# A Perceiver layer on eight cores: heads in pairs in 64-row halves, keys in two fp32r parts, maxima read over two banks

## The chip, the cores and the metric

The kernel is one program on the 8 cores of one Trainium2 chip. Every batch of four has two cores, and each core writes its own 128 rows of the output. The metric is the device time in microseconds (us) of the slowest core. In each core TensorE (PE) multiplies into PSUM, which has eight banks of 512 f32 columns; VectorE (DVE), ScalarE (ACT) and GpSimd (POOL) work on PSUM and SBUF; SyncE (SP) issues DMAs. The engines wait for each other by semaphores.

## The reference

B = 4, T = 256 queries, S = 4096 context rows, D = 256, 16 heads of 16, no row masked.

```python
x = x + xattn(layernorm(x), ctx, mask, Wq, bq, Wkv, bkv, Wout, bout, 16)   # softmax(q k^T / 4) v, Wout
x = x + decay_attn(layernorm(x), Wq, Wk, Wv, Wo, gates)                    # S = r S + (1 - r) v k^T; y = q S
x = x + ffn(layernorm(x))                                                  # top 2 of 8 experts and a shared one
```

The change is in the first line, cross attention: 256 queries a core against all 4096 keys, in each head.

## The kernel before, in words

**Front.** The context comes in 8 chunks of 512 columns (`ctx_raw`). ScalarE rounds a chunk to fp32r (`ctx_high`, L673), VectorE makes what is left (`ctx_low`, L849). `project_keys` (L395) multiplies 12 times for a chunk, three products of high and low parts for each half of the contraction and of the heads; `project_values` (L407) runs `LAG` = 2 chunks behind it. ScalarE, VectorE and POOL cut each chunk's keys into three bf16 parts (`kp`; L690, L673, L881, L317). The layer norm of the queries (L845), their transposes (L380) and projection stand at chunk 1; their three bf16 parts go through DRAM and come back as rows of `qall`.

**Rows.** A head's keys are copied by DMA (`key_rows`, L220) into one of four buffers `kslot`: six groups of 16 rows, which against six groups in `qall` give the products of the parts, then a mask row and three rows of ones. Against these three stand, in `qall`, the three bf16 parts of each query's negated maximum, so a score leaves TensorE with its maximum taken off.

**Maxima.** Ahead of a head's scores each query's maximum over all keys is found: `max_block` (L430) makes 128 queries x 512 keys in bank 4 or 5, `max_read` (L891) reduces the bank. A head has 16 such blocks, all heads 256. 24 are made ahead of the loop (`EARLY`, `LEAD`). The last gives `nm` (L896); POOL splits it (L331), TensorE transposes the parts, ScalarE copies them into `qall`.

**Loop.** 16 heads x 8 steps = 128 steps, each of four tiles of 128 keys. `scores` (L453) makes four tiles of 128 keys x 256 queries in two banks, ScalarE takes the exponential of all 1024 columns into one of two buffers `pT` (L747), `weigh` (L466) multiplies each tile with `vall` (16 values and a one), into four groups of 17 PSUM rows. In a step TensorE does

```python
max_block; scores(s); max_block; weigh(s - 1)
```

by an order written out by hand. Each head's sums go through `accS`, two transposes and a reduction into `o_un` (L921).

**Other queues.** SP issues the fills in order of heads; a fill of a buffer waits until the scores of its last head are made (`s2_done`). At head 4 SP issues the late loads, the weights of the parts behind (L269, L270), and, behind a wait for `ao_padded`, four pieces of `ao_pad` (L273). POOL makes the constants of these parts at head 2 (L343 to L366).

**Behind the loop** come the output projection, the decay attention and the experts, with multiplications that only keep TensorE busy (`keep_warm`, L478).

Of the kernel before, what the change touches and what calls it, by code (L numbers as in the profile page):

```python
# [7 lines left out]
F32 = mybir.dt.float32  # L16
# [8 lines left out]
P = 128  # L25
# [33 lines left out]
PIECES = [(0, 0, 4), (1, 0, 4), (0, 4, 7), (0, 7, 8), (1, 4, 8)]  # L59

RUNS = [(0, 0, 8), (1, 0, 4), (2, 0, 6), (3, 0, 2), (1, 4, 8), (4, 0, 8)]
RUN_START = {PIECES[i][0] * TASKS + PIECES[i][1] * NQ + lo: i for i, lo, _ in RUNS}
ORDER = ([PIECES[i][0] * TASKS + PIECES[i][1] * NQ + k for i, lo, hi in RUNS for k in range(lo, hi)] + list(range(2 * TASKS, H * TASKS)))
LEAD = 24
LAG = 2
FIRST = 6
EARLY = {c: (KTC * (c - FIRST), KTC * (c - FIRST + 1)) for c in range(FIRST, NCH + LAG)}

SPLIT_BEFORE = {0: 1, 1: 2, 3: 4, 4: 5, 5: 6, 6: 7}

WARM = {"rows": 2, "lead": 6, "on": 11, "ln2": 19, "copy": 3, "qv": 8, "ln3": 14}

def build(nc, x, ctxT_in, mask, carry_in, Wq, Wkv, Wout, bias_cols, rows_all, AqT, AkT, AvT, AoT, gateT, guT, downT, out):
    with ExitStack() as top:
# [11 lines left out]
        q_dram = nc.dram_tensor("q_parts", [NC, 3, P, T], BF16)  # L86
# [28 lines left out]
        region.close()
# [13 lines left out]
        sb("region", [P, (RAW + 2 * PARTS) * NC * CH])  # L129
# [965 lines left out]
```

## Time and profile before

| what | value |
|---|---|
| time, median of 2 runs | 346.82 us (346.53 to 347.12) |
| the profiled execution | 348.17 us, span of its slowest core 346.4 |
| spans of all cores | 341.5 to 346.4 us |
| mean clock granted to TensorE, by core | 0.97 to 0.984 |
| PE busy | 317.5 us, 92% of the span |
| DVE busy | 237.4 us, 69% |
| ACT busy | 200.0 us, 58% |
| POOL busy | 54.2 us, 16% |
| chain that ended last, by engine | PE 71%, issue 11%, DVE 6%, DMA 6% |
| chain, by line | L466 20%, L430 19%, L453 17% |

The span runs from the first to the last instruction of the slowest core; the profiled execution's own time has some more around it. Busy shares are means over a front, a loop and an end with different limits. The chain follows the work that ended last back from the last instruction, at each step to what released it; a line's share says how much of the end time stands on it.

### The profile page before, as it was taken

The numbers are of one execution on the slowest core, as the hardware profiler recorded it, in microseconds if no ns is written. First come the engines' busy times: TensorE is split into PE (matmuls) and PEld (weight loads), VectorE is DVE, ScalarE is ACT, GpSimd is POOL, SyncE is SP. The second block draws the span as 40 slices with busy tenths as digits, with TensorE's granted clock in tenths as the row PEclk, the third lists the DMA queues.
The fourth block names the chain that finished last, engine by engine and source line by source line (L and its number), as shares of the span: only waits on it lengthen the run. The fifth ranks groups of instructions, "written<-read, shape, count | busy, mean of one in ns | idle before, by whom it ended". The sixth has DMA issues, their size and how long they took to land.

```text
span 346.4 us, 6143 instructions; the slowest of 8 cores (341.5 to 346.4 us)
## 1 busy us (share of the span) xinstructions
PE 317.5 (92%) x2425; PEld 168.7 (49%) x2425; DVE 237.4 (69%) x413; ACT 200.0 (58%) x270; POOL 54.2 (16%) x115
## 2 busy tenths in 40 slices
PE   0559995998999999999999999999999999989996
PEld 0448894893343444444444444443444435645554
DVE  1586625578988888888888888888888204366341
ACT  2346837442667667667676667667667882370132
POOL 1352764220008200000000000000000000000000
PEclk9969996999999999999999999999999999996999
DMA  7521765016779963253254154143100000000000
GB/s 181 156 91 61 160 140 113 20 35 126 100 111 300 269 159 61 33 93 63 30 91 72 23 91 79 14 94 77 17 2 2 0 2 0 2 0 0 3 0 15
DMA packets 11932, 24.99 MB, mean 72 GB/s; under 512 B 3104, under 2 KB 7296, under 8 KB 10304
## 3 DMA queue, kind: packets, MB, share of 16 engines
q1 hardware_dynamic: 11488, 24.34, 33.8%
q8 instruction: 19, 0.31, 0.4%
q10 hardware_dynamic: 416, 0.26, 0.4%
q14 instruction: 9, 0.07, 0.1%
HBM read 11.45 MB, written 0.52 MB: 35 GB/s over the span
## 4 chain that ended last, share of the span: by engine, by line
PE 71%; issue 11%; DVE 6%; DMA 6%; ACT 3%; SPq 2%; POOL 0%; POOLq 0%
PE ps L466 20%; PE ps L430 19%; PE ps L453 17%; DMA ctx_raw<-in_ctxT 4%; PE ps L395 4%; PE ps L407 3%; PE ps L380 2%; PE ps L640 2%; SPq L249 2%; PE ps L478 1%; DMA q_parts<-qp 1%; DVE pm L891 1%; PE ps L651 1%; DVE ctx_low L849 1%; ACT ctx_high L673 1%
## 5 line engine op out<-in xcount | busy, mean ns | idle before, releaser
L891 DVE TENSOR_REDUCE pm<-ps 128x1 f32<-128x512 f32 x256 | 171.4, 690 | 29.0 <-PE ps L430 28.9
L747 ACT ACTIVATE pT<-ps 128x1024 f32<-128x1024 f32 x128 | 131.0, 1024 | 55.7 <-PE ps L453 55.3
L430 PE MATMUL ps<-kslot,qall 97*128 97x512 bf16 x256 | 98.4, 386 | 1.7 <-DVE pm L891 1.2
L466 PE MATMUL ps<-pT,vall 128*17 128x256 f32 x1024 | 80.2, 385 | 0.9 <-ACT pT L747 0.8
L453 PE MATMUL ps<-qall,kslot 100*128 100x256 bf16 x512 | 77.3, 273 | 0.0
L453 PEld LDWEIGHTS ps<-qall,kslot 100*128 100x128 bf16 x512 | 47.8, 97 | 20.0 <-issue 3.4
L430 PEld LDWEIGHTS ps<-kslot,qall 97*128 97x128 bf16 x256 | 24.6, 96 | 56.2 <-DVE pm L891 39.3
L466 PEld LDWEIGHTS ps<-pT,vall 128*17 128x17 f32 x1024 | 17.0, 95 | 39.7 <-issue 35.9
L395 PE MATMUL ps<-ctx_high,wkv_high 128*128 128x512 f32 x32 | 16.0, 500 | 17.4 <-DVE ctx_low L849 12.7
L331 POOL CAST mt<-nm 128x2 bf16<-128x2 f32 x16 | 3.0, 188 | 175.3 <-DVE nm L896 175.3
L317 POOL TENSOR_TENSOR kp<-rest,kp 128x512 bf16<-128x512 f32 x16 | 20.7, 1315 | 27.4 <-ACT kp L673 27.3
L849 DVE TENSOR_TENSOR ctx_low<-ctx_raw,ctx_high 128x1024 fp32r<-128x1024 f32 x8 | 11.6, 1453 | 19.3 <-ACT ctx_high L673 19.3
L407 PE MATMUL ps<-wkv_high,ctx_high 128*128 128x256 f32 x64 | 20.7, 323 | 0.0
L407 PE MATMUL ps<-wkv_high,ctx_low 128*128 128x256 f32 x64 | 18.1, 282 | 0.0
L407 PE MATMUL ps<-wkv_low,ctx_high 128*128 128x256 f32 x64 | 18.0, 281 | 0.0
L478 PE MATMUL ps<-identb 128*128 128x512 bf16 x73 | 17.6, 379 | 0.0
L395 PEld LDWEIGHTS ps<-ctx_high,wkv_high 128*128 128x128 f32 x32 | 7.6, 238 | 19.6 <-issue 12.9
L690 ACT ACTIVATE kp<-ps,cols 128x512 bf16<-128x512 f32 x16 | 10.6, 684 | 9.7 <-PE ps L395 9.7
L881 DVE SCALAR_TENSOR_TENSOR rest<-ps,cols,kp 128x512 f32<-128x512 f32 x16 | 11.6, 744 | 5.3 <-ACT kp L690 4.9
L395 PE MATMUL ps<-ctx_low,wkv_high 128*128 128x512 f32 x32 | 15.0, 469 | 0.0
L673 ACT ACTIVATE vall<-ps 128x512 f32<-128x512 f32 x16 | 9.8, 615 | 8.9 <-PE ps L407 8.9
L921 DVE TENSOR_REDUCE o_un<-ps 128x34 f32<-128x136 f32 x16 | 4.7, 291 | 14.8 <-PE ps L380 14.8
(188 smaller groups left out, 292.9 us busy)
## 6 DMA issues: line engine op xcount, KB each, us to landing
kslot<-kp SPq DMA_DIRECT2D x84, 128.0 KB, 4.4
ctx_raw<-in_ctxT SPq DMA_DIRECT2D x8, 512.0 KB, 6.5
gu<-in_guT SPq DMA_DIRECT2D x1, 2304.0 KB, 12.1
kslot<-kp SPq DMA_DIRECT2D x18, 64.0 KB, 4.3
wd<-in_downT SPq DMA_DIRECT2D x1, 1152.0 KB, 14.3
qall<-q_parts SPq DMA_DIRECT2D x12, 64.0 KB, 2.7
wkv_sb<-in_Wkv SPq DMA_DIRECT2D x1, 512.0 KB, 4.6
q_parts<-qp SPq DMA_DIRECT2D x1, 384.0 KB, 4.7
```

The costliest lines, as they stand in the source:

```text
L317: pool.tensor_tensor(kp[:, g, 2, cols], rest[g][:, :], kp[:, g, 1, cols], ALU.subtract).then_inc(sem("k_low"), 1)
L395: m = pe.matmul(ps[:, 2 + g, :], wkv[wi][:, dc, g * P:(g + 1) * P], part[:, dc, :], start=n == 0, stop=n == len(SPLIT_PASSES) - 1)
L407: m = pe.matmul(ps[:, pair, j * D:(j + 1) * D], part[:, dc, t * P:(t + 1) * P], wkv[wi][:, dc, D:2 * D], start=n == 0, stop=n == len(SPLIT ...
L430: pe.matmul(ps[:, 4 + n % 2, :], qall[0:ROWS + 1, h, qt * P:(qt + 1) * P], kslot[slot][0:ROWS + 1, kc * CH:(kc + 1) * CH], start=True, sto ...
L453: m = pe.matmul(ps[:, 2 * (s % 2) + j // 2, (j % 2) * T:(j % 2 + 1) * T], kslot[h % SLOTS][:, kt * P:(kt + 1) * P], qall[:, h, :], start=T ...
L466: m = pe.matmul(ps[32 * j:32 * j + HD + 1, 6 + h % 2, 0:T], vall[:, h, 4 * u + j, :], pT[s % 2][:, j, :], start=u == 0, stop=u == UNITS - ...
L478: pe.matmul(ps[:, bank, :], identb[:, :], identb[:, :].unsqueeze(1).broadcast_to([P, 4, P]), start=True, stop=True)
L673: return act.activation(dst, src, ACT.Copy)
L747: act.activation(pT[s % 2][:, :, :], ps[:, 2 * (s % 2):2 * (s % 2) + 2, :].rearrange("p a (j t) -> p (a j) t", j=2), ACT.Exp, scale=SCALE) ...
L849: dve.tensor_tensor(ctx_low[c % PARTS][:, :, :], ctx_raw[c % RAW][:, :, :], ctx_high[c % PARTS][:, :, :], ALU.subtract).then_inc(sem("ctx_ ...
L881: dve.scalar_tensor_tensor(out=rest[g][:, :], in0=ps[:, 2 + g, :], scalar=bk_col[:, g:g + 1], in1=kp[:, g, 0, cols], op0=ALU.add, op1=ALU. ...
L891: dve.tensor_reduce(pm[:, par, qt, kc:kc + 1], ps[:, 4 + n % 2, :], AX.X, ALU.max).then_inc(sem("max_read"), 1)
```

## The change

**Pairs in halves.** Two heads share a buffer: one in rows 0 to 63, one in rows 64 to 127. A half holds the mask row, two rows of ones for the parts of the maximum, and from row 16 three groups of 16 rows of fp32r keys, high, low and high. `qall` is [128, 8 pairs, 256]. There are three buffers `kslot`, filled with 1.0 by POOL; the keys' third part and POOL's L317 are gone. Scores and maximum blocks are fp32r matmuls on 64 rows, the two halves one behind the other. A step now has two key tiles of two heads; 8 pairs x 16 steps are again 128 steps.

**Maxima.** They are made in 171 events, alternately `both` (the two heads' blocks in banks 4 and 5, read by one reduction of 1024 columns) and `one` (one head's block in bank 6). 38 events stand ahead of the loop, 133 in it, in its first 54 doubles (a double is two steps). An event waits until the event of its own kind before it has been read. VectorE splits the maximum into two parts, and SP moves them into `qall` by four small DMAs a pair (`max_rows`, L292).

**Weighing.** Seven `pT` buffers; in every second double TensorE weighs four steps one behind the other.

**Front and queues.** The projected queries are split on ScalarE and VectorE and turned on TensorE, without DRAM. POOL makes `ctx_low` of chunks 3 to 7. ScalarE's `ctx_high` of a coming chunk stands between the two halves of the values. The late loads, and POOL's constants, wait for all fills, and on SP's queue the maxima rows of pairs 6 and 7 stand behind them. Sixteen `keep_warm` multiplications stand at the very start. The scores keep banks 0 to 3; the sums of the weighing have bank 7, and `accS` is turned in bank 6 as an event of its own (`turn`). The parts behind the loop stay, save that the mean of the heads is taken in two pieces.

```diff
+PAIRS = H // 2
+STEPS_A_PAIR = KT // 2
+STEPS = PAIRS * STEPS_A_PAIR
+ROWS = 64
+PART0 = 16
+K_PARTS = (0, 1, 0)
+SLOTS = 3
+RAW = 3
+PARTS = 4
+LAG = 2
...
+PIECES = [(0, 0, 2), (1, 0, 2), (0, 2, 4), (1, 2, 4), (0, 4, 6), (1, 4, 6), (0, 6, 7), (0, 7, 8), (1, 6, 8)]
+FILLS = [(p, lo, lo + NCH // 2) for p in range(len({i for i, _, _ in PIECES}), PAIRS) for lo in (0, NCH // 2)]
...
+    units = [(p, kc, qt) for p, lo, hi in PIECES + FILLS for kc in range(lo, hi) for qt in range(NQ)]
+    events = []
+    for k in range(0, len(units), 3):
+        mine = units[k:k + 3]
+        events.append(("both", *mine[0]))
+        if len(mine) > 1:
+            events.append(("one", *mine[1], 0))
+        if len(mine) > 2:
+            events.append(("both", *mine[2]))
+        if len(mine) > 1:
+            events.append(("one", *mine[1], 1))
+    return events
...
+AHEAD = 2
+BEFORE_LOOP = sum(EARLY.values()) + AHEAD
+DOUBLES = STEPS // 2
+HALF_PAIR = STEPS_A_PAIR // 2
...
+    rest, last = MAXIMA[BEFORE_LOOP:], DOUBLES - HALF_PAIR - 2
+    table, done = [], 0
+    for d in range(DOUBLES + 2):
+        upto = len(rest) * min(d + 1, last) // last
+        mine, done = rest[done:upto], upto
+        first, second = mine[:-1], mine[-1:]
+        if d % HALF_PAIR == 2 and d > HALF_PAIR or d == DOUBLES + 1:
+            second = second + [("turn", d // HALF_PAIR - 1)]
+        table.append((first, second))
+    return table
...
+HIGH_BEFORE = {0: 2, 2: 3, 3: 4, 4: 5, 5: 6, 6: 7}
+LOWS_BY_DVE = 3
...
+                if p >= SLOTS:
+                    sp.wait_ge(sem("s2_done"), STEPS_A_PAIR * (p - SLOTS) + STEPS_A_PAIR // 2 * (half + 1))
+                key_rows(p, half * NCH // 2, (half + 1) * NCH // 2, sem(f"filled{p % SLOTS}{half}"))
...
+            def max_rows(p):
+                sp.wait_ge(sem("mt_ready"), p + 1)
+                for g in range(2):
+                    for j in range(2):
+                        sp.dma_start(qall[ROWS * g + 1 + j:ROWS * g + 2 + j, p, :].bitcast(F32).rearrange("o (q t) -> o q t", t=NQ),
+                                     mt[:, p % 2, j, g, :].bitcast(F32)).then_inc(sem(f"max_rows{p % 2}"), 16)
...
+            fill(7, 0)
+            max_rows(5)
+            fill(7, 1)
+            for s in range(SLOTS):
+                for half in range(2):
+                    sp.wait_ge(sem(f"filled{s}{half}"), FILLED * 2)
+            late_loads = [(aqT, AqT), (akT, AkT), (avT, AvT), (aoT, AoT), (gT, gateT), (gu, guT)]
...
+            sp.wait_ge(sem("ao_padded"), 1)
+            for hh in range(HPB):
+                sp.dma_start(ao_pad[32 * hh:32 * hh + HD, :, :],
+                             AoT.rearrange("(a h e) o -> h e a o", h=HPB, e=HD)[hh]).then_inc(sem("late_loaded"), 16)
+            max_rows(6)
+            max_rows(7)
...
+            pool.memset(kslot[1][:, :].bitcast(F32), 1.0).then_inc(sem("slot_ones"), 1)
+            def split_low(c):
+                pool.wait_ge(sem("ctx_highs"), c + 1)
+                pool.tensor_tensor(ctx_low[c % PARTS][:, :, :], ctx_raw[c % RAW][:, :, :], ctx_high[c % PARTS][:, :, :],
+                                   ALU.subtract).then_inc(sem("ctx_lows_pool"), 1)
...
+                    pe.wait_ge(sem("ctx_lows_pool"), c - LOWS_BY_DVE + 1)
...
+            def max_block(bank, p, kc, qt, g):
+                rows = slice(ROWS * g, ROWS * (g + 1))
+                return pe.matmul(ps[:, bank, :], qall[rows, p, qt::NQ],
+                                 kslot[p % SLOTS][rows, kc * CH:(kc + 1) * CH], start=True, stop=True)
...
+                if BEFORE[n] >= 0:
+                    pe.wait_ge(sem("ring_read"), BEFORE[n] + 1)
+                if e[0] == "both":
+                    max_block(4, *e[1:], 0)
+                    max_block(5, *e[1:], 1).then_inc(sem("ring_made"), 1)
+                elif e[0] == "one":
+                    max_block(6, *e[1:]).then_inc(sem("ring_made"), 1)
...
+                for j in range(2):
+                    for g in range(2):
+                        rows = slice(ROWS * g, ROWS * (g + 1))
+                        kt = 2 * u + j
+                        m = pe.matmul(ps[:, 2 * (s % 2) + g, j * T:(j + 1) * T],
+                                      kslot[p % SLOTS][rows, kt * P:(kt + 1) * P], qall[rows, p, :], start=True, stop=True)
...
+                for g in range(2):
+                    for j in range(2):
+                        i = 2 * g + j
+                        m = pe.matmul(ps[32 * i:32 * i + HD + 1, 7, (p % 2) * T:(p % 2 + 1) * T], vall[:, 2 * p + g, 2 * u + j, :],
+                                      pT[s % 7][:, i, :], start=u == 0, stop=u == STEPS_A_PAIR - 1, tile_position=(0, 32 * i))
...
+            for d in range(DOUBLES + 2):
+                first, second = LOOP[d]
+                if d < DOUBLES:
+                    scores(2 * d)
+                for _ in first:
+                    ring_event(made)
+                    made += 1
+                if d < DOUBLES:
+                    scores(2 * d + 1)
+                for _ in second:
+                    ring_event(made)
+                    made += 1
+                if d % 2 == 0 and 2 <= d <= DOUBLES:
+                    for s in range(2 * d - 4, 2 * d):
+                        weigh(s)
...
                     values(c - LAG, 0)
+                if c in HIGH_BEFORE:
+                    split_high(HIGH_BEFORE[c])
...
+                if s >= 7:
+                    act.wait_ge(sem("pv_done"), s - 6)
...
+                    dve.tensor_reduce(pm[:, p % 2, :, qt, kc], ps[:, 4:6, :], AX.X, ALU.max).then_inc(sem("ring_read"), 1)
+                elif e[0] == "one":
+                    _, p, kc, qt, g = e
+                    dve.tensor_reduce(pm[:, p % 2, g, qt, kc:kc + 1], ps[:, 6, :], AX.X, ALU.max).then_inc(sem("ring_read"), 1)
...
+                dve.wait_ge(sem("ring_read"), LAST_OF[p] + 1)
+                dve.tensor_reduce(nm[:, par, :, :], pm[:, par, :, :, :], AX.X, ALU.max,
+                                  negate=True).then_inc(sem("nm_ready"), 1)
+                if p >= 2:
+                    dve.wait_ge(sem(f"max_rows{par}"), 64 * (p // 2))
+                dve.wait_ge(sem("nm_ready"), p + 1)
+                dve.tensor_copy(mt[:, par, 0, :, :], nm[:, par, :, :]).then_inc(sem("mt_high"), 1)
+                dve.wait_ge(sem("mt_high"), p + 1)
```

TensorE in the loop, one step, before (a number behind a name is that of the buffer, x3 stands for three alike, `waits` names the semaphores that an instruction waits for):

```order
L466 MATMUL ps<-pT1,vall 17x256 [waits exp_done]
L466 MATMUL ps<-pT1,vall 17x256 x3
L430 MATMUL ps<-kslot0,qall 128x512 [waits max_read]
L453 MATMUL ps<-qall,kslot2 128x256 [waits exp_done]
L453 MATMUL ps<-qall,kslot2 128x256 x3
L430 MATMUL ps<-kslot0,qall 128x512 [waits max_read]
```

TensorE in the loop, one double and the weighing behind it, after (L513 scores, L470 maximum block, L528 weighing; two more pairs of rows of L528 follow, for pT6 and pT0):

```order
L513 MATMUL ps<-qall,kslot0 128x256 [waits exp_done]
L513 MATMUL ps<-qall,kslot0 128x256 x3
L470 MATMUL ps<-kslot2,qall 128x512 [waits ring_read] x2
L470 MATMUL ps<-kslot2,qall 128x512
L513 MATMUL ps<-qall,kslot0 128x256 [waits exp_done]
L513 MATMUL ps<-qall,kslot0 128x256 x3
L470 MATMUL ps<-kslot2,qall 128x512 [waits ring_read]
L528 MATMUL ps<-pT4,vall 17x256 [waits exp_done]
L528 MATMUL ps<-pT4,vall 17x256 x3
L528 MATMUL ps<-pT5,vall 17x256 [waits exp_done]
L528 MATMUL ps<-pT5,vall 17x256 x3
```

Before, a weighing of four matmuls stood between every two maximum blocks; now sixteen stand together, once in four steps.

ScalarE in the front, one chunk, before:

```order
L673 ACTIVATE ctx_high0<-ctx_raw1 128x1024 [waits v_proj,ctx_loaded1]
L690 ACTIVATE kp<-ps,cols 128x512 [waits k_proj] x2
L673 ACTIVATE vall<-ps 128x2x16x16 [waits v_proj]
L673 ACTIVATE kp<-rest0 128x512 [waits k_rest]
L673 ACTIVATE kp<-rest1 128x512 [waits k_rest]
L673 ACTIVATE vall<-ps 128x2x16x16 [waits v_proj]
```

ScalarE in the front, one chunk, after:

```order
L765 ACTIVATE kp<-ps,cols 128x512 [waits k_proj] x2
L748 ACTIVATE vall<-ps 128x2x16x16 [waits v_proj]
L748 ACTIVATE ctx_high0<-ctx_raw1 128x1024 [waits v_proj,ctx_loaded1]
L748 ACTIVATE vall<-ps 128x2x16x16 [waits v_proj]
L765 ACTIVATE kp<-ps,cols 128x512 [waits k_proj] x2
```

The high part of a coming chunk stood ahead of the copies of a chunk's keys; it now stands behind them and behind the copy of a first half of values, which waits for TensorE.

SP's queue at the late loads, before:

```order
L220 DMA kslot0<-kp 16x4096 [waits s2_done]
L220 DMA kslot0<-kp 16x4096 x5
L269 DMA aqT<-in_AqT 128x2x256 [waits v_evacuated]
L269 DMA akT<-in_AkT 128x2x256
L269 DMA avT<-in_AvT 128x2x256
L269 DMA aoT<-in_AoT 128x2x256
L269 DMA gT<-in_gateT 128x2x8
L269 DMA gu<-in_guT 128x2x2304
L270 DMA wd<-in_downT 128x9x256
L273 DMA ao_pad<-in_AoT 16x4x256 [waits ao_padded]
L273 DMA ao_pad<-in_AoT 16x4x256 x3
L220 DMA kslot1<-kp 16x4096 [waits s2_done]
```

SP's queue at the late loads, after:

```order
L269 DMA kslot1<-kp 16x2048 x5
L343 DMA aqT<-in_AqT 128x2x256 [waits filled11,filled20,filled10,filled21,filled01,filled00]
L343 DMA akT<-in_AkT 128x2x256
L343 DMA avT<-in_AvT 128x2x256
L343 DMA aoT<-in_AoT 128x2x256
L343 DMA gT<-in_gateT 128x2x8
L343 DMA gu<-in_guT 128x2x2304
L344 DMA wd<-in_downT 128x9x256
L347 DMA ao_pad<-in_AoT 16x4x256 [waits ao_padded]
L347 DMA ao_pad<-in_AoT 16x4x256 x3
L292 DMA qall<-mt 1x128x2 [waits mt_ready]
L292 DMA qall<-mt 1x128x2 x3
```

The loads stood between fills in the middle of the loop; they now stand behind the last fill, and ahead of the rows of the maxima of the last two pairs.

## Rows read from the trace of the kernel before

**Rows 1.** Windows: us, then busy time (instructions) of each engine, clock granted, DMA.

```profile
84.60:270.30 185.70, 185.45 (x1675) 78.32 (x1675) 160.12 (x260) 127.97 (x145) 18.77 (x72) 1.00 0.44 84
```

**Rows 2.** The chain of waits: start us, us, what (front; loop).

```profile
22.16 5.18 PE ps L395 x12
...
65.00 2.72 PE ps L395 x12
...
197.97 0.20 PE ps L380 x2
...
199.49 0.32 PE ps L430
199.81 0.44 PE ps L453 x4
200.25 0.22 PE ps L430
200.47 0.56 PE ps L466 x8
```

**Rows 3.** Timeline, VectorE in the loop: start us, us, what, idle before.

```profile
201.38 1.35 DVE L891 TENSOR_REDUCE pm<-ps 128x1 f32<-128x512 f32 x2 [0.19 <-PE ps L430]
```

**Rows 4.** Timeline, ScalarE at the loop's end.

```profile
281.66 2.12 ACT L747 ACTIVATE pT<-ps 128x1024 f32<-128x1024 f32 x2 [0.16 <-PE ps L453]
```

**Rows 5.** Timeline, TensorE: keys of chunk 3; first scores.

```profile
34.77 0.47 PE L395 MATMUL ps<-ctx_high,wkv_high 128*128 128x512 f32 x1
...
84.68 0.61 PE L453 MATMUL ps<-qall,kslot 100*128 100x256 bf16 x4
```

**Rows 6.** Page, costliest groups: out<-in xcount, busy us, mean ns, idle before.

```profile
L891 DVE TENSOR_REDUCE pm<-ps 128x1 f32<-128x512 f32 x256 | 171.4, 690 | 29.0 <-PE ps L430 28.9
...
L921 DVE TENSOR_REDUCE o_un<-ps 128x34 f32<-128x136 f32 x16 | 4.7, 291 | 14.8 <-PE ps L380 14.8
```

**Rows 7.** Timeline, VectorE and TensorE just ahead of the loop.

```profile
79.13 3.14 DVE L891 TENSOR_REDUCE pm<-ps 128x1 f32<-128x512 f32 x5 [0.26 <-PE ps L430]
...
79.88 0.39 PE L430 MATMUL ps<-kslot,qall 97*128 97x512 bf16 x1 [0.57 <-DVE pm L891]
```

**Rows 8.** Timeline, TensorE, values of a chunk.

```profile
67.57 0.28 PE L407 MATMUL ps<-wkv_high,ctx_high 128*128 128x256 f32 x1
67.68 0.28 PE L407 MATMUL ps<-wkv_high,ctx_low 128*128 128x256 f32 x1
```

**Rows 9.** Timeline, the late loads on SP's queue and POOL's constants.

```profile
99.91 0.57 SPq L269 DMA_DIRECT2D aqT<-in_AqT  x1
...
104.56 0.48 SPq L270 DMA_DIRECT2D wd<-in_downT  x1
...
105.64 1.79 POOL L343 MEMSET one_head<- 16x2048 f32 x1
...
113.06 0.95 POOL L366 MEMSET ao_pad<- 128x1024 f32 x1
```

**Rows 10.** DMA issues: count, KB each, median us from issue to landing.

```profile
kslot<-kp SPq DMA_DIRECT2D x84, 128.0 KB, 4.4
...
wd<-in_downT SPq DMA_DIRECT2D x1, 1152.0 KB, 14.3
...
kslot<-mrow SPq DMA_DIRECT2D x4, 8.0 KB, 2.5
```

**Rows 11.** Timeline, POOL and VectorE in the layer norm of the front.

```profile
16.38 3.70 POOL L305 MEMSET kslot<- 4x2048 f32 x2
...
16.58 3.65 DVE L845 TENSOR_SCALAR sxn<-x_sb,mv,rstd 128x256 f32<-128x256 f32 x2
```

**Rows 12.** Timeline, ScalarE's copy and split; POOL's subtraction, later in the front.

```profile
35.86 0.61 ACT L673 ACTIVATE vall<-ps 128x512 f32<-128x512 f32 x1
36.35 1.05 ACT L673 ACTIVATE ctx_high<-ctx_raw 128x1024 fp32r<-128x1024 f32 x1
...
70.61 2.28 POOL L317 TENSOR_TENSOR kp<-rest,kp 128x512 bf16<-128x512 f32 x2 [4.15 <-ACT kp L673]
```

More of the change, by code:

```diff
@@ new lines @@
+LOOP = loop_table()
+EVENTS = MAXIMA[:BEFORE_LOOP] + [e for first, second in LOOP for e in first + second]
+LAST_OF = {p: max(n for n, e in enumerate(EVENTS) if e[0] != "turn" and e[1] == p) for p in range(PAIRS)}
+TURN_OF = {e[1]: n for n, e in enumerate(EVENTS) if e[0] == "turn"}
+SOURCE = {(p, kc): i for i, (p, lo, hi) in enumerate(PIECES + FILLS) for kc in range(lo, hi)}
+FIRST_OF = {}
+for _n, _e in enumerate(EVENTS):
+    if _e[0] != "turn" and SOURCE[_e[1], _e[2]] not in FIRST_OF.values():
+        FIRST_OF[_n] = SOURCE[_e[1], _e[2]]
@@ L73, in build @@
+BEFORE = [max([m for m in range(n) if (EVENTS[m][0] == "both") == (e[0] == "both")], default=-1) for n, e in enumerate(EVENTS)]
+HIGH_BEFORE = {0: 2, 2: 3, 3: 4, 4: 5, 5: 6, 6: 7}
+LOWS_BY_DVE = 3
+WARM = {"start": 16, "rows": 2, "on": 11, "ln2": 19, "copy": 3, "qv": 8, "ln3": 14}
 def build(nc, x, ctxT_in, mask, carry_in, Wq, Wkv, Wout, bias_cols, rows_all, AqT, AkT, AvT, AoT, gateT, guT, downT, out):
@@ L366, in constants @@
                 pool.memset(ao_pad[:, :, :], 0.0).then_inc(sem("ao_padded"), 1)
-            for h in range(H):
-                split_max(h)
-                if h == 2:
-                    constants()
+            constants()
             inverse_root("ln2", NQ)
@@ L854, in _ @@
+            weights_low(0)
             split_low(0)
             dve.wait_ge(sem("x_loaded"), 16)
[L856 to L865 removed]
@@ L898, in _ @@
+            layer_norm("ln1", [(x_sb[:, t, :], sxn[:, t, :]) for t in range(NQ)], lambda: split_low(1))
             dve.wait_ge(sem("cols_loaded"), 16)
+            made = 0
             for c in range(NCH + LAG):
-                if c in SPLIT_BEFORE:
-                    split_low(SPLIT_BEFORE[c])
                 if c < NCH:
-                    key_rest(c, 0)
-                    key_rest(c, 1)
+                    key_low(c, 0)
+                    key_low(c, 1)
+                    for _ in range(EARLY.get((c, "keys"), 0)):
+                        ring_event(made)
+                        made += 1
+                if c == 0:
+                    weights_low(1)
+                    split_low(2)
@@ L929, in _ @@
+                if c >= LAG:
+                    for pair in range(2):
+                        for _ in range(EARLY.get((c, pair), 0)):
+                            ring_event(made)
+                            made += 1
+            while made < len(EVENTS):
+                ring_event(made)
+                made += 1
+            dve.wait_ge(sem("ring_read"), len(EVENTS))
+            dve.reciprocal(rden[:, :, :, :], o_un[:, :, :, :, HD]).then_inc(sem("rden_ready"), 1)
             dve.wait_ge(sem("rden_ready"), 1)
[L930 to L931 removed]
```

595 lines of the change are left out of this document (266 added, 329 removed).

## The prediction

> **What bounds the kernel now.** I read the stretches first, then the chain of waits, then single steps. [rows 1]: from 84.6 to 270.3 us TensorE is busy without a gap, at full clock; VectorE is busy 160 us of 186, ScalarE 128. The chain [rows 2] stays on TensorE there: one step is a maximum block 0.32, scores 0.44, a maximum block 0.22 and weighing 0.56, in all 1.54 us. VectorE reads two maxima in 1.35 us of each step [rows 3], and two exps take 2.12 [rows 4]. So TensorE bounds the loop, VectorE is 0.2 us behind it, ScalarE 0.5. The weighing's 0.56 holds two passes over 256 columns, 0.43 together as the scores' four, and some 0.12 until another shape of tile may start; the change the other way is the 0.10 by which the one maximum block is longer than the other.
>
> The first scores start at 84.68 [rows 5]; the last weighing ends at 285.7, so the loop takes 201.0 us for 128 steps. The 60.7 us behind it are the same code in both kernels, save that the mean is taken in two pieces (+0.2).
>
> **The change part by part: the loop.** As many matmuls are made per step; what changes is which wait for which.
>
> VectorE. A read of 512 columns takes 690 ns alone [rows 6], 628 in a row (five in 3.14 us, [rows 7]). From 136 to 512 columns the rows of [rows 6] differ by 399 ns, so 512 columns more add 0.54: a double read is an estimated 1.17, a single 0.63, 0.90 an event on the mean. 38 of the 171 events are made ahead of the loop, 4 in its first two doubles, 129 in the 26 pairs of doubles (four steps each) behind them: 4.96 in such a pair, 4.46 us of reading, 1.12 a step where it was 1.35.
>
> TensorE, in four steps, if the two 64-row halves run at once: scores 4 x 0.24, events 4.96 x 0.22, weighing 4 x 0.43, and 0.22 for two changes of tile instead of eight: 4.0 us, below VectorE. If the halves take turns: 4 x 0.44 for the scores [rows 2], 1.6 for the events: 5.3. No row of before shows a 64-row half. The nearest rows: fp32r matmuls of 256 columns, each with a new f32 weight, follow at 0.11 [rows 8], no slower than the bf16 scores. I take the halves as running at once and keep the other end for the range; 4.0 is the floor, since the weighing is not touched. A page speaks against the change: the Trainium skill, "TensorE: Matmul & The Clock Gate", section "LDWEIGHTS (loading the stationary operand)", has a load's time go by its columns, not by its rows, at P / 1.2 ns. By it the four loads of a step would be an estimated 0.43 us and scores of half height would gain nothing; the 0.11 between two loads of 128 columns in [rows 8] fits that too. The sum would be some 5 us longer.
>
> The new wait. An event may be made only when the event of its kind before it has been read, so VectorE has two at most in stock: 1.80 us of reading. Between the read that frees the last event ahead of a weighing and the next event stand, on TensorE: 0.12 until it sees that read's end (a read ends at 79.76, the next block starts at 79.88, [rows 7]), 0.32 for the event and the change of tile, 4 x 0.43 + 0.12, scores 0.24, and 0.43 until the new event can be read (0.39 of [rows 7] and a hand-over): 2.95 us. VectorE thus stands still for 1.14 in each pair of doubles: 4.46 + 1.14 = 5.60 us, 1.40 a step where 1.54 was. ScalarE's four exps (4.2) fit in it, and seven buffers keep them from waiting for the weighing.
>
> The loop's sum: the first two doubles 3.6, and 1.6 for a clock that will have fallen in the wait ahead of them; 26 x 5.60 = 145.6; the small operations on the maxima, now VectorE's, 0.7 for each of six pairs, half of them inside its wait: 2; 20 steps without maxima, where the weighing makes ScalarE wait: 0.12 + 0.24 + 0.10 + 1.84 + 0.24 + 0.20, then two exps 2.12, are 4.86 for four, 5 x 4.86 = 24.3; 0.7 to the end. 177.8.
>
> Two late rows come on top. SP's queue holds the late loads, a wait for ao_pad, and only then the maxima rows of pair 6. The last fill goes when step 79 has its scores, takes six issues of 0.57 [rows 9] and 4.4 to land [rows 10]; then the loads start, and POOL's constants (8.4 us, from 105.6 to 114.0, [rows 9]). In before wd landed 14.3 us behind its issue, 19 behind the first load's. So pair 6's rows land some 27 us behind step 79, and scores(96) want them after 8.4 doubles of 2.8, 23.7: about 4 us. Pair 7's come some 2 late, as its last event stands two doubles ahead. I take 6, from 0 to 10. Loop: 183.8 for 201.0, **-17.2**.
>
> **The front.** Here the change costs. TENSOR_SCALAR of the layer norm waits until POOL's memsets are over (3.65 for two, beside memsets of 3.70, [rows 11]); behind the root POOL now has one memset of 4096 where it had three of 2048, so sxn is done at 18.0, not 20.2. But the second chunk's keys now go ahead of the transposes: 18.9 to 24 at the low clock (12 matmuls in 5.18, [rows 2]); transposes, copy and projection to 27.4; keys of chunk 2 to 30.1 (2.72, [rows 2]), when the query's parts (0.7 + 1.05 + 0.7) are ready too; 16 transposes of 0.11 (two in 0.20, [rows 2]) to 31.9; half of chunk 0's values 1.42 to 33.4. What goes, the query's way through DRAM, lay beside chunk 2. Chunk 3's keys started at 34.77 [rows 5]. Now they wait until ScalarE has copied that half (the next starts 0.5 later) and made the high part (1.05), and POOL the low part: two TENSOR_TENSORs of 512 take 2.28, so one of 1024 an estimated 2.3 [rows 12]. That is 37.7.
>
> The same chain paces chunks 3 to 7: keys 2.72, half the values 1.42, its end 0.17, copy 0.5, high 1.05, low 2.3, hand-overs 0.25: 8.4, and 8.85 where two events follow the keys. TensorE's own work would be 6.7. Chunk 7's keys start at 37.7 + 2 x 8.4 + 2 x 8.85 = 72.2. From there VectorE is last: its key part to 76.6, events 20 to 23 to 80.2, events 24 to 36 (7 double, 6 single, 12.0, and 1.3 of gaps) to 93.5, the small operations 0.7, four DMA issues of 0.57 and 2.5 to land, as the mask row [rows 10]: scores at 99, not 84.7. **+14.3**. By then 57 blocks are made, not 24, which the loop's sum counts already.
>
> Sum: -17.2 + 14.3 + 0.2 = -2.7. The profiled execution has 348.17 (span 346.4 and 1.8 around it), 1.35 above the median of the runs, 346.82. From the median: **344**.
>
> **The rivals.** Forecast A, 344, by itself from 336 to 353: 0.1 us a change of tile (52 of them, 5), POOL's part (0.3 x 5), the late rows (from 0 to 10). What a measurement of this kernel can tell from no change is about 2%: 339.9 to 353.8.
>
> B: the front keeps TensorE's own pace, 6.7 a chunk, and the late rows land in time. For it: POOL's price is that of another operation, and 1.0 would do to hide it; nothing else is queued behind the loads. Against: ScalarE's order, in which the next chunk's high part stands behind the copy of values. It decides from 1.5 us less in the chain of a chunk. 8.4 and 6 less: 330.
>
> C, slower: the two halves take turns. That adds 0.22 for scores and, at every other event, 0.22 for each of two blocks on the stretch in which VectorE waits: 0.43 x 26 = 11.2, 1 in the last 20 steps, 2 in the front: 358. It decides from 0.38 us more in a pair of doubles. For it: no row shows two halves at once. Against: [rows 8]. The Trainium skill, "TensorEngine Tiling (Array Packing)", section "Key Properties", has tiles run independently, and a change of mode drain the engine; [rows 2] bears out the second with its 0.10 and 0.12, and no row here the first.
>
> That the change doesn't do what it says is C. That VectorE is not left without work while four steps are weighed would give 29 us more; the order of the rows excludes it.
>
> **How the numbers follow.** A 0.44, B 0.32, C 0.24. Of A 0.07 lies below 339.9 and 0.02 above 353.8, of C 0.03 below that. Faster by over 2%: 0.32 + 0.07 = 0.39; slower: 0.24 + 0.02 - 0.03 = 0.23; same: 0.38. The range runs from a little below B, 326, to a little above C, 361.
>
> **What would show it.** Right: scores start near 99; ahead of the keys of chunks 4 to 7 TensorE waits for POOL's ctx_low; VectorE stands still for a good 1.1 us once in four steps, released by the maximum block behind the weighing; two blocks of a double event start within 0.02 us; a double read takes 1.2; TensorE waits for pair 6's rows ahead of step 96. Wrong: blocks of a pair 0.2 us apart (C); scores before 92 (B); a weighing of four steps that takes well over 1.9 us, which lengthens all 26 pairs; or a double read at twice the single, 0.1 us an event, 13 us in all.

## The result, and the profile after

The changed kernel takes 376.68 us (median of 11 runs; before 346.91), 1.087 times the time before, 95% interval 1.084 to 1.089. It is 30 us slower, where 344 was forecast. Some executions ran with the cores of one die at a lower clock: the ratios, and the times of the experiments, leave these out, and of e6, whose profiled execution was one of them, other cores are read.

The page of after, of its slowest core:

```profile
span 375.3 us, 5850 instructions; the slowest of 8 cores (363.6 to 375.3 us)
...
PE 303.7 (81%) x2403; PEld 185.6 (49%) x2403; DVE 213.7 (57%) x325; ACT 177.4 (47%) x230; POOL 36.4 (10%) x39
...
PEclk9769899999869889999899899997798799997899
...
PE 48%; DVE 19%; issue 12%; DMA 6%; POOL 5%; ACT 4%; SPq 4%; POOLq 0%; ACTq 0%; DVEq 0%
...
L952 DVE TENSOR_REDUCE pm<-ps 128x2 f32<-128x1024 f32 x85 | 104.0, 1224 | 38.0 <-PE ps L470 37.2
...
L955 DVE TENSOR_REDUCE pm<-ps 128x1 f32<-128x512 f32 x86 | 58.7, 682 | 25.5 <-PE ps L470 25.5
```

PE, DVE, ACT and POOL are busy for less time than before, and none is busy throughout: VectorE reads for 162.7 us where it read 171.4 [rows 6], but waits 63.5 us for maximum blocks, where it waited 29.0.

TensorE's timeline, keys of chunks 3, 4, 5 and 7, and the first scores, against [rows 5]:

```profile
38.17 0.50 PE L452 MATMUL ps<-ctx_high,wkv_high 128*128 128x512 f32 x1 [2.62 <-POOL ctx_low L381]
48.30 0.50 PE L452 MATMUL ps<-ctx_high,wkv_high 128*128 128x512 f32 x1 [1.12 <-POOL ctx_low L381]
56.86 0.50 PE L452 MATMUL ps<-ctx_high,wkv_high 128*128 128x512 f32 x1 [1.12 <-POOL ctx_low L381]
...
75.69 0.50 PE L452 MATMUL ps<-ctx_high,wkv_high 128*128 128x512 f32 x1 [0.30 <-POOL ctx_low L381]
103.60 0.80 PE L513 MATMUL ps<-qall,kslot 64*128 64x256 f32 x4 [5.11 <-DMA qall<-mt]
```

The span is some 29 us longer. Of that the front has 18.9 (103.60 for 84.68), the loop 9.8 (the last weighing ends at 314.3, so 210.7 for 201.0), the end 0.1.

The chain of waits in the loop, two weighings, against the loop's part of [rows 2]:

```profile
117.84 1.85 PE ps L528 x32
119.69 0.43 PE ps L513 x4
120.41 1.23 DVE pm L952
121.63 0.59 DVE pm L955
122.24 1.24 DVE pm L952
123.52 0.51 PE ps L470 x2
124.03 3.36 PE ps L528 x32
```

The chain changes engines: a weighing, scores, three reads, a last block, a weighing. The second weighing takes nearly twice as long for the same work: TensorE's clock is at half in it. TensorE in that weighing and in longer stretches of the loop (us; PE busy, weight loads, DVE, ACT, POOL; clock, DMA), against [rows 1]:

```profile
124.20:127.60 3.40, 3.40 (x34) 1.38 (x28) 1.09 (x1) 0.00 (x0) 0.00 (x0) 0.50 0.00 0
...
146.00:182.00 36.00, 28.12 (x322) 17.09 (x314) 26.30 (x33) 22.75 (x25) 0.00 (x0) 1.00 0.40 65
182.00:216.00 34.00, 28.35 (x281) 15.43 (x281) 23.02 (x30) 19.13 (x22) 0.00 (x0) 0.90 0.42 59
284.00:304.00 20.00, 16.18 (x151) 7.92 (x149) 1.51 (x5) 11.68 (x14) 0.00 (x0) 0.74 0.02 1
```

Before, TensorE was busy 185.45 of 185.70 us at clock 1.00. Now it is busy 28 of 36 and 28 of 34; in the first of these stretches the clock holds, but in the loop it falls to half (1.2 GHz) in nine short stretches between 110 and 303 us, besides the two behind long waits for maxima rows.

VectorE's timeline around the weighings that start at 156.30 and 163.68, the second with a turn ahead of it:

```profile
158.94 0.69 DVE L955 TENSOR_REDUCE pm<-ps 128x1 f32<-128x512 f32 x1 [1.29 <-PE ps L470]
159.55 1.22 DVE L952 TENSOR_REDUCE pm<-ps 128x2 f32<-128x1024 f32 x1
160.68 0.68 DVE L955 TENSOR_REDUCE pm<-ps 128x1 f32<-128x512 f32 x1
...
163.78 0.30 DVE L958 TENSOR_REDUCE o_un<-ps 128x68 f32<-128x136 f32 x1 [0.60 <-PE ps L432]
166.32 1.23 DVE L952 TENSOR_REDUCE pm<-ps 128x2 f32<-128x1024 f32 x1 [2.23 <-PE ps L470]
```

TensorE's timeline, that turn, and the scores of step 96:

```profile
163.24 0.51 PE L432 MATMUL ps<-ident,accS 128*128 128x128 f32 x2 [1.33 <-DVE pm L955]
...
264.32 0.80 PE L513 MATMUL ps<-qall,kslot 64*128 64x256 f32 x4 [4.64 <-DMA qall<-mt]
```

The starts of the weighings, from 110.62 to 284.71, give 26 periods of four steps. They sort by what stands in them. Two double and three single events with nothing else take 5.53 us (twelve periods hold this work), three double and two single 6.18 (eleven), two and two 5.06 (two). A period whose weighing runs at half clock is 1.62 longer with the same events (7.15 for 5.53, three times). A turn costs 1.85 in a period of the first kind (7.38), 0.6 in one of the second. The cores of this one execution show the price of the clock too: core 3, with 27.6 us of its loop at half clock, takes 204.0 for it, core 7, with 41.1, takes 210.7, and the other six lie between.

### The profile page after: what moved, and what is told of

Same layout as the page of the kernel before. It is cut to its first block, busy times and chain, and to the rows that moved or that the text cites. A ratio compares the mean times of both kernels' runs of the same rounds, so it can differ in the third digit from the quotient of the medians.

```text
span 375.3 us, 5850 instructions; the slowest of 8 cores (363.6 to 375.3 us)
## 1 busy us (share of the span) xinstructions
PE 303.7 (81%) x2403; PEld 185.6 (49%) x2403; DVE 213.7 (57%) x325; ACT 177.4 (47%) x230; POOL 36.4 (10%) x39
## 4 chain that ended last, share of the span: by engine, by line
PE 48%; DVE 19%; issue 12%; DMA 6%; POOL 5%; ACT 4%; SPq 4%; POOLq 0%; ACTq 0%; DVEq 0%
PE ps L528 17%; DVE pm L952 12%; PE ps L470 7%; PE ps L452 7%; PE ps L513 6%; DVE pm L955 5%; PE ps L464 4%; POOL ctx_low L381 3%; DMA ctx_raw<-in_ctxT 3%; DMA qall<-mt 2%; PE ps L715 2%; PE ps L432 2%; ACT pT L817 2%; SPq L347 2%; ACT ctx_high L748 2%
## 5 line engine op out<-in xcount | busy, mean ns | idle before, releaser
L952 DVE TENSOR_REDUCE pm<-ps 128x2 f32<-128x1024 f32 x85 | 104.0, 1224 | 38.0 <-PE ps L470 37.2
L470 PE MATMUL ps<-kslot,qall 64*128 64x512 f32 x256 | 74.8, 464 | 24.7 <-DVE pm L952 18.8
L513 PE MATMUL ps<-qall,kslot 64*128 64x256 f32 x512 | 66.3, 313 | 20.7 <-ACT pT L817 10.9
L528 PE MATMUL ps<-pT,vall 128*17 128x256 f32 x1024 | 76.3, 447 | 0.3 <-ACT pT L817 0.3
L955 DVE TENSOR_REDUCE pm<-ps 128x1 f32<-128x512 f32 x86 | 58.7, 682 | 25.5 <-PE ps L470 25.5
L513 PEld LDWEIGHTS ps<-qall,kslot 64*128 64x128 f32 x512 | 49.3, 194 | 47.1 <-issue 18.7
L470 PEld LDWEIGHTS ps<-kslot,qall 64*128 64x128 f32 x256 | 33.2, 196 | 42.1 <-DVE pm L952 19.4
L528 PEld LDWEIGHTS ps<-pT,vall 128*17 128x17 f32 x1024 | 29.9, 109 | 34.5 <-issue 15.8
L765 ACT ACTIVATE kp<-ps,cols 128x512 fp32r<-128x512 f32 x16 | 11.0, 689 | 26.7 <-PE ps L452 26.7
L927 DVE SCALAR_TENSOR_TENSOR kp<-ps,cols,kp 128x512 fp32r<-128x512 f32 x16 | 11.9, 750 | 20.0 <-ACT kp L765 20.0
L381 POOL TENSOR_TENSOR ctx_low<-ctx_raw,ctx_high 128x1024 fp32r<-128x1024 f32 x5 | 11.9, 2371 | 45.6 <-ACT ctx_high L748 45.6
L452 PE MATMUL ps<-ctx_low,wkv_high 128*128 128x512 f32 x32 | 14.6, 455 | 0.0
```

What stands on the lines that cost most here:

```text
L381: pool.tensor_tensor(ctx_low[c % PARTS][:, :, :], ctx_raw[c % RAW][:, :, :], ctx_high[c % PARTS][:, :, :], ALU.subtract).then_inc(sem("ctx ...
L452: m = pe.matmul(ps[:, 2 + g, :], wkv[wi][:, dc, g * P:(g + 1) * P], passes_of(c)[ti][:, dc, :], start=n == 0, stop=n == len(SPLIT_PASSES) - 1)
L470: return pe.matmul(ps[:, bank, :], qall[rows, p, qt::NQ], kslot[p % SLOTS][rows, kc * CH:(kc + 1) * CH], start=True, stop=True)
L513: m = pe.matmul(ps[:, 2 * (s % 2) + g, j * T:(j + 1) * T], kslot[p % SLOTS][rows, kt * P:(kt + 1) * P], qall[rows, p, :], start=True, stop ...
L528: m = pe.matmul(ps[32 * i:32 * i + HD + 1, 7, (p % 2) * T:(p % 2 + 1) * T], vall[:, 2 * p + g, 2 * u + j, :], pT[s % 7][:, i, :], start=u ...
L927: dve.scalar_tensor_tensor(out=kp[:, g, 1, cols_of], in0=ps[:, 2 + g, :], scalar=cols[:, g:g + 1], in1=kp[:, g, 0, cols_of], op0=ALU.add, ...
```

## The experiments

A ratio is to the kernel before, run on the same chip, with its 95% interval behind it; e8, e9, e10 and e12 hold several edits.

**e1.** ScalarE makes the high part of the coming chunk first again, ahead of the copies of keys; POOL's ones for the values wait for all turned queries (`qn_turned` 4, not 1).

```diff
-HIGH_BEFORE = {0: 2, 2: 3, 3: 4, 4: 5, 5: 6, 6: 7}
+HIGH_BEFORE = {0: 2}
+HIGH_FIRST = {2: 3, 3: 4, 4: 5, 5: 6, 6: 7}
...
+                if c in HIGH_FIRST:
+                    split_high(HIGH_FIRST[c])
                 if c < NCH:
                     key_high(c, 0)
```

> ScalarE makes the high part of the coming chunk ahead of the copies of a chunk's keys, as in the kernel before; all else is the changed kernel. Theory (the chain ScalarE, POOL, TensorE paces the front at 8.6 us a chunk, and low-clock stretches add to it): ahead of the keys of chunks 4 to 7 TensorE no longer waits for POOL, a chunk takes about 7.0 us, the first scores start near 93 instead of 103.6, time about 366. Rival (VectorE, with key parts and maximum reads, is as slow as the chain): chunk 7's keys come earlier but the first scores stay above 99, time 372 or more.

Measured 369.51, ratio 1.065 (1.060 to 1.069). TensorE's timeline, keys of chunks 5 and 6:

```profile
50.39 0.50 PE L453 MATMUL ps<-ctx_high,wkv_high 128*128 128x512 f32 x1
...
59.46 0.50 PE L453 MATMUL ps<-ctx_high,wkv_high 128*128 128x512 f32 x1
```

The wait for POOL is gone and chunks 3 and 4 take 7.2 to 7.4 us. The next two take 9.0, with two more events each: TensorE is busy 8.6 us of these and waits 0.5 for VectorE's reads. The first scores start at 96.5, not 93. The time lies between the theory's 366 and the rival's 372. ScalarE's order is worth 7 of the 18.9 us; behind chunk 7 VectorE comes last, with maxima ready at 92.6.

**e2.** The maxima rows of pair 6 go ahead of the late loads on SP's queue.

```diff
             fill(7, 1)
+            max_rows(6)
...
-            max_rows(6)
             max_rows(7)
```

> The maxima rows of pair 6 stand ahead of the late loads on SP's queue. Theory (4.64 us of wait ahead of step 96 and the fallen clock behind it): time about 371, no wait for the rows ahead of step 96. Rival (step 96 is late anyway, since the maxima of pair 6 are just ready): under 1.5 us, 375.5.

373.53, 1.075 (1.070 to 1.081). No wait for rows stands ahead of step 96, as in the theory, but the gain is 3 us of the 6 expected.

**e3.** The turn goes behind the weighing, into the next double.

```diff
-        if d % HALF_PAIR == 2 and d > HALF_PAIR or d == DOUBLES + 1:
+        if d % HALF_PAIR == 3 and d > HALF_PAIR:
+            first = [("turn", d // HALF_PAIR - 1)] + first
+        if d == DOUBLES + 1:
             second = second + [("turn", d // HALF_PAIR - 1)]
...
-                if u == 0 and p >= 2:
-                    pe.wait_ge(sem("acc_copied"), p - 1)
+                if u == 0 and p:
+                    pe.wait_ge(sem("acc_copied"), p)
```

> The transposes of a pair's sums stand at the start of the next double, behind the weighing and ahead of its events, instead of between the last event and the weighing; the first weighing of a pair waits for ScalarE's copy by itself. Theory (a turn holds TensorE until VectorE has read the last single block, 1.33 us, and lets VectorE run dry, 2.2 us instead of 1.3): six turns give 2 to 2.5 us each, 12 to 15 us, time about 363. Rival (the copy on ScalarE is what is late, so the first weighing of a pair waits in its place): 0 to 4 us, 373 or more.

373.00, 1.077 (1.069 to 1.085): the rival's number, but not its reason, since no first weighing of a pair waits. The theory's mechanism is there at a smaller size: no turn holds TensorE, and the period that took 7.38 takes 5.55 (weighings at 158.04 and 163.59). But the turn now stands in the next period, which takes 6.90 where the same events without a turn take 6.18, so a part of its cost has only moved. On the mean of the cores the loop is 3.8 us shorter (203.9 for 207.7).

**e4.** One step is weighed at a time. The copy of a pair's sums moves two steps ahead, since a pair's first weighing must stand behind it.

```diff
+                if 1 <= d <= DOUBLES and d % HALF_PAIR != 1:
+                    weigh(2 * d - 2)
+                if d < DOUBLES:
                     scores(2 * d + 1)
...
-                if d % 2 == 0 and 2 <= d <= DOUBLES:
-                    for s in range(2 * d - 4, 2 * d):
-                        weigh(s)
+                if 1 <= d <= DOUBLES:
+                    if d % HALF_PAIR == 1:
+                        weigh(2 * d - 2)
+                    weigh(2 * d - 1)
```

> One step is weighed behind each step's scores and events instead of four together; ScalarE copies a pair's sums two steps earlier, all else is the changed kernel. Theory (four steps weighed together leave VectorE and ScalarE without work, TensorE then waits for both, and its clock falls): VectorE has no idle stretch over 0.5 us in a cycle, the granted clock stays at 1.0 in the loop, four steps take about 4.9 us instead of 6.75, time about 331. Rival A (a change of tile costs much more than 0.11 us with halves, and eight of them stand in four steps): four steps take 5.8 or more, 350 to 360. Rival B (the exponentials with two score buffers set the pace, whatever is weighed when): less than 10 us, 367 or more.

358.45, 1.033 (1.028 to 1.038), a gain of 18 us, and the time of rival A. A step with one event on TensorE's timeline, and two stretches of the loop:

```profile
142.16 0.63 PE L528 MATMUL ps<-pT,vall 128*17 128x256 f32 x8
...
142.72 0.50 PE L513 MATMUL ps<-qall,kslot 64*128 64x256 f32 x4
143.06 0.39 PE L470 MATMUL ps<-kslot,qall 64*128 64x512 f32 x2
...
143.38 0.63 PE L528 MATMUL ps<-pT,vall 128*17 128x256 f32 x8
```

```profile
140.00:160.00 20.00, 18.92 (x199) 8.73 (x197) 16.37 (x19) 14.56 (x16) 0.00 (x0) 1.00 0.48 80
...
240.00:260.00 20.00, 12.61 (x89) 5.84 (x92) 7.69 (x10) 6.93 (x8) 0.00 (x0) 0.64 0.34 101
```

TensorE is busy 94% of the time from 116 to 244 us, at full clock. A step with one event takes 1.22, so four take the 4.9 expected, but the fifth event and the turn come on top: without the wait for pair 6's rows the first 96 steps take 137.9 us, 5.75 for four, where the changed kernel took 156.1, 6.50. Then pair 6's rows hold scores for 6.7 us and the clock falls behind it: a faster loop meets the late rows harder. That, and the dearer changes of tile (1.22 less 0.24, 0.23 and 0.43 leaves 0.32 a step, where I had 0.22), make the miss against 331; rival A's dearer tiles are thus one part of it.

**e5.** Two steps are weighed together, `weigh(2 * d - 2)` and `weigh(2 * d - 1)` at the end of each double; the copy of a pair's sums moves as in e4.

> Two steps are weighed together at the end of each double, ScalarE copies a pair's sums two steps earlier, all else is the changed kernel. Theory (VectorE has one double and one single read, 1.8 us, in stock; what stands between two events with two steps weighed is 2.1 us, with four steps 2.95): VectorE stands still for about 0.3 us behind each weighing, half the changes of tile of single steps, four steps take 5.1 to 5.2 us, the clock stays at 1.0, time 348 to 352. Rival (the changes of tile cost little and the stock is used up by two steps already): four steps take 5.6 or more, time 358 or more.

357.2 (two runs), ratio 1.028 (1.024 to 1.033), which overlaps e4's. Without the wait for pair 6's rows 96 steps take 140.6 us, 5.86 for four: the rival's period, and its time but for 1 us. Periods without a turn or a low clock take 5.06 with two double events and 5.62 with three, so the theory's 5.1 to 5.2 holds for the first kind alone. VectorE does stand still 0.3 to 0.5 us behind a weighing, as the theory has it, and the clock falls twice ahead of the late rows. Ones and twos cost about the same, by different waits.

**e6.** TensorE is given matmuls of a zero weight in its waits.

```diff
+            def fill_wait(d):
+                p = (d - 1) // HALF_PAIR
+                pe.wait_ge(sem("naught_made"), 1)
+                for i in range(2):
+                    pe.matmul(ps[32 * i:32 * i + HD + 1, 7, (p % 2) * T:(p % 2 + 1) * T], naught[:, :],
+                              ident[:, :].unsqueeze(1).broadcast_to([P, 2, P]), start=False, stop=False, tile_position=(0, 32 * i))
...
+                free = 0 < d < DOUBLES and d % 2 == 0 and d % HALF_PAIR != 2
+                if free:
+                    fill_wait(d)
                 if d < DOUBLES:
                     scores(2 * d)
...
+                if free:
+                    fill_wait(d)
                 for _ in second:
```

> The changed kernel, still with four steps weighed together, with four matmuls of a zero weight added in every second double (into sums that they leave as they are), at the two places where TensorE waits for ScalarE and VectorE ahead of a weighing. Theory (the granted clock falls to 0.5 for some 3.5 us because TensorE waits, and each fall costs 1.6 us in a weighing and some more in scores): the falls in the middle of the loop go, those behind the waits for maxima rows stay, time 362 to 368. Rival (the falls cost nothing that the other engines wait for, or do not come from these waits): the added work, two changes of tile and 0.4 us in four steps, shows as 0 to 10 us more, 377 to 387.

385.52, 1.111 (1.105 to 1.117): the rival's number. `naught` holds zeros, so the sums stay as they are. On core 2 the falls between 117 and 210 us are gone, and its loop takes 206.0 us where that core took 206.8 in the changed kernel, so the added work took about what the clock gave. On core 7 five of the nine falls are left, and its loop takes 217.4 for 210.7. What a fall costs is thus read from the periods of equal work and from the cores above, and isn't shown by an edit.

**e7.** The maxima of pair 0 come first; `EARLY` loses six events, two at (5, "keys"), (9, 0) and (9, 1) each.

```diff
-PIECES = [(0, 0, 2), (1, 0, 2), (0, 2, 4), (1, 2, 4), (0, 4, 6), (1, 4, 6), (0, 6, 7), (0, 7, 8), (1, 6, 8)]
+PIECES = [(0, 0, 2), (1, 0, 2), (0, 2, 4), (1, 2, 4), (0, 4, 6), (0, 6, 7), (0, 7, 8), (1, 4, 6), (1, 6, 8)]
```

> The maxima of pair 0 are all made ahead of the second half of pair 1's, and 32 events stand ahead of the loop instead of 38; all else is the changed kernel. Theory (the start of the loop hangs on the events read ahead of it, and VectorE reads them without a gap behind chunk 7): first scores at about 98 instead of 103.6, six events more in the loop cost 3 us, time about 373. Rival (an event costs the same in the loop as ahead of it): 376 to 377.

386.83, 1.114 (1.110 to 1.119): both wrong. SP's queue, and the first scores:

```profile
91.66 3.65 SPq L269 DMA_DIRECT2D kslot<-kp  x6
95.36 2.47 SPq L292 DMA_DIRECT2D qall<-mt  x4
```

```profile
102.45 0.80 PE L513 MATMUL ps<-qall,kslot 64*128 64x256 f32 x4 [10.05 <-DMA qall<-mt]
```

The maxima are ready at 94.2, 5.5 us earlier than in the changed kernel, but their rows wait behind a fill on SP's queue, and then land 4.6 us behind the last issue. So the start gains 1 us, while the loop, with six more events in it, takes ten more (220.9 for 210.7), with 55 us of it at the low clock for 41. At the rate of the changed kernel's cores, 6.7 us of loop for 13.5 at half clock, the clock would be an estimated 7 of the ten.

**e8.** The edits of e1, e2, e4 and e7.

> The edits of three runs and one step weighed at a time, together: high parts first, maxima rows of pair 6 ahead of the late loads, pair 0 first with 32 events ahead, weighing in ones. Theory (the losses stand one behind the other and add up): 358.5 less 7.2 for the front, 8 to 11 for the wait of 6.7 us ahead of step 96 and the fallen clock behind it, 3 for pair 0: 337 to 341. Rival (VectorE's reading takes the place of what is taken away in the front): 345 or more.

344.46, 0.991 (0.988 to 0.994), a little faster than before, and between the theory and the rival: the first scores wait 9.7 us for rows, until 96.64.

**e9.** As e8, with the turn of e3, and pair 0's rows on ScalarE's queue.

```diff
+            act.wait_ge(sem("mt_ready"), 1)
+            for g in range(2):
+                for j in range(2):
+                    act.dma_start(qall[ROWS * g + 1 + j:ROWS * g + 2 + j, 0, :].bitcast(F32).rearrange("o (q t) -> o q t", t=NQ),
+                                  mt[:, 0, j, g, :].bitcast(F32)).then_inc(sem("max_rows0"), 16)
             for s in range(STEPS):
                 act.wait_ge(sem("s2_done"), s + 1)
```

> The four edits, and with them two more: the maxima rows of pair 0 go through ScalarE's DMA queue, and the transposes of a pair's sums stand behind the weighing. Theory (with four edits the rows of pair 0 are ready at 88.7 us but wait on SP's queue behind fills, and the first scores start at 96.6; a turn still holds TensorE 0.8 to 1.05 us): first scores at about 92, time 337 to 341. Rival (the rows land late because the fills take the DMA engines, whatever queue they are in): first scores at 95 or later, time 342 to 345.

343.62, 0.988 (0.984 to 0.991): the rival. The rows' issue, and the first scores:

```profile
88.94 2.71 ACTq L823 DMA_DIRECT2D qall<-mt  x4
```

```profile
96.84 0.80 PE L515 MATMUL ps<-qall,kslot 64*128 64x256 f32 x4 [9.73 <-DMA qall<-mt]
```

On SP `max_rows(0)` is left out. The rows leave as soon as the last small operation has ended (88.9), and land 5.2 us behind their last issue; SP issues twelve pieces of fills from 86.7 to 94.5. The Trainium skill, "DMA: Bandwidth & Descriptors", section "Issuing engines are not separate DMA queues", has the DMAs of all issuing engines run on the same 16 and interleave; this run agrees.

**e10.** As e9, with twos.

> As the run before it, but with two steps weighed together. Theory (what two together save in changes of tile they lose in waits of VectorE and TensorE): within 3 us of the run before it, 336 to 343. Rival (VectorE's stock of 1.8 us covers two steps, and half the changes of tile are saved): four steps in 5.1 us, 10 us less than the run before it, 326 to 331.

341.58, 0.981 (0.977 to 0.985): 2 us below e9, as the theory has it, with intervals that touch.

**e11.** The changed kernel with scores half by half, `for g` outside `for j`.

> The changed kernel with the scores of one half made both ahead of those of the other, instead of by turns. Theory (two halves run at once only where a matmul of one follows one of the other, so four scores take three passes of 0.107 us instead of two): scores take about 0.1 us more a step, of which half lies on the path, 3 to 10 us more than the changed kernel, 380 to 387. Rival (the halves take turns in any order, or the weight loads set the pace): no difference, 374.5 to 379.

378.36, 1.088 (1.084 to 1.092): no difference, the rival's number. TensorE takes as long in either order: four scores and the change of tile 0.34. So the halves needn't alternate to run at once; why, isn't shown. Of this run, and of after:

```profile
147.22 0.50 PE L513 MATMUL ps<-qall,kslot 64*128 64x256 f32 x4
147.56 0.40 PE L470 MATMUL ps<-kslot,qall 64*128 64x512 f32 x2
```

```profile
146.92 0.50 PE L513 MATMUL ps<-qall,kslot 64*128 64x256 f32 x4
147.26 0.39 PE L470 MATMUL ps<-kslot,qall 64*128 64x512 f32 x2
147.49 0.40 PE L513 MATMUL ps<-qall,kslot 64*128 64x256 f32 x4
147.73 0.40 PE L470 MATMUL ps<-kslot,qall 64*128 64x512 f32 x1
```

**e12.** As e10, but pair 0's rows on SP, ahead of the fill.

```diff
+            max_rows(0)
             fill(2, 0)
-            max_rows(0)
```

> As the run with two steps weighed together and all edits, but the maxima rows of pair 0 stand on SP's queue ahead of both fills of pair 2, instead of on ScalarE's queue beside them. Theory (four rows of 1 KB landed 5 us late because fills of the keys were under way, on whatever queue): the rows land within 2 us of their last issue, first scores at about 93 instead of 97.5, time 336 to 338. Rival (the fill is then late for pair 2's maxima, and VectorE waits for it early in the loop): 340 to 343.

334.67, 0.965 (0.961 to 0.968): the fastest, 12 us below the kernel before, and 1 below the theory's range. SP's queue, and the first scores:

```profile
88.72 2.40 SPq L295 DMA_DIRECT2D qall<-mt  x4
91.17 7.36 SPq L272 DMA_DIRECT2D kslot<-kp  x12
```

```profile
92.57 0.80 PE L516 MATMUL ps<-qall,kslot 64*128 64x256 f32 x4 [5.67 <-DMA qall<-mt]
```

The rows land 1.5 us behind their last issue, and the fill is not late: VectorE's longest wait early in the loop is that of e10 (1.75 for 1.76). The loop takes 181.8 us. On no core of e8 to e10 does the clock fall in the loop behind its start, in e12 once on two cores.

## Why the prediction was wrong

**Right in mechanism and size.** The two halves run at once: four scores behind an event take 0.24 (rows at e11, after), and the two blocks of a double event start within 0.01 us and take 0.23 together, as one block took before (0.22, [rows 2]). So the case in which they take turns, which had the slow side of my chances, did not come, though the time did. The rule of the Trainium skill, "TensorE: Matmul & The Clock Gate", section "LDWEIGHTS (loading the stationary operand)", is for one load; I added four one behind the other, an estimated 0.43. Here four loads and their matmuls take 0.24, so the measurement decides. The Trainium skill, "TensorEngine Tiling (Array Packing)", section "Key Properties", has different tiles load and multiply in parallel; the trace agrees. Double reads stand 1.13 apart (1.17 estimated), VectorE runs dry for 1.29 behind a weighing (1.14). In the front chunk 3's keys start at 38.17 (37.7) and the chain through ScalarE and POOL takes 8.56 a chunk (8.4), with TensorE waiting for `ctx_low`, 1.12 us ahead of chunks 4 and 5 and 0.3 ahead of 6 and 7. The end is 0.1 longer (0.2).

**Right by luck.** Pair 6's rows hold step 96 for 4.64, where I had about 4. They land 31.8 us behind the scores of step 79, not 27, and step 96 wants them 27.2 behind these, not 23.7: two misses that nearly cancel.

**The step that failed: "The loop's sum".** It gave 183.8; the loop took 210.7.
- "1.6 for a clock that will have fallen" was the only price of the clock. I had TensorE at work 4.0 us of 5.6 and gave its waits no price beyond themselves. The clock fell in nine more stretches, at 1.62 each 14.6 us. No row of before shows TensorE waiting in the loop [rows 1], so this was a case without a row, and it belonged among the rivals, at the price that [rows 2] show for twelve matmuls at either clock, 5.18 and 2.72. My own sign of being wrong came with it: nine weighings of four steps took 3.4 to 3.6 us instead of 1.9.
- The turns had no price; the sum has no term for them. A turn takes the single event's bank, stands between the last event and the weighing, and is waited for with the stock used up: 1.85 three times and 0.6 three times, 7.4.
- The periods: 12 of 5.53, 11 of 6.18, two of 5.06 and a last of 5.41 are 149.9, where 26 x 5.60 was 145.6: 4.3.

These make 26.3. The late rows and the small operations came some 2 cheaper than the 6 and 2 I had. Ahead of the first weighing stand 7.0 us, where I had 5.2; the last 1 us I could not place.

**The front** was mis-sized, by 4.6 of 18.9: chunk 3's keys ran at low clock behind TensorE's wait (10.1 us to the next chunk instead of 8.56), two chunks took 9.4 with their events, and the reading behind chunk 7 had gaps.

**What the runs show in its place.** Four weighings in a row cost 18 to 20 us against one or two (e4, e5), ScalarE's order 7 (e1), the late rows 3 (e2), the turn 3 to 4, within an interval of some 3 either way (e3). I had called the four-step weighing a loss of 1.14 a period on top of a gain; it is a loss of that and of the clock. Once TensorE is kept at work the change's own idea pays: in e12 it is busy 118 of 134 us (102 to 236) at clock 0.99, and the loop is 181.8 us for 201.0, while the front is still 8 us later than before.

## What to carry to other kernels

Work grouped on the bounding engine starves the engines it feeds by its whole length less what they have in stock. Once TensorE waits itself its clock may fall too, as here nine times: cost a new wait of TensorE at the lower clock as well, at least as a rival. An operation that shares a buffer ring with others needs a price for its place in the ring, not only for its work. Small transfers on which a loop's start hangs go ahead of the large ones.

## What the hardware showed that I had not expected

- TensorE's clock fell in a loop whose waits were 0.2 to 1.5 us long. With 28.1 of 36 us busy it stayed at full speed, with 28.4 of the next 34 it fell twice; with 19 of 20 busy (e4) it stayed. What decides between the first two is open.
- Four rows of 1 KB landed 1.5 us behind their last issue ahead of the fills (e12), 4.6 and 5.2 beside them (e7, e9), from either issuing queue. In the changed kernel pair 6's rows landed 5.5 behind theirs (last issue at 258.8), behind the late loads.
- Whether matmuls of two halves alternate or stand two and two made no difference (e11).
